# A fused transformer block on eight cores: Hadamard butterfly on the activations in place of the weights, and an oscillator whose first stage has no phi

## The chip, the cores and the metric

One Trainium2 chip, all 8 cores, each with one sequence of the batch (256 tokens of 512 channels) and its own copy of the weights. The cores don't talk to each other. The time is the device time of the slowest core in microseconds; a run is one launch. Engines: TensorE (PE, with its weight loads PEld), VectorE (DVE), ScalarE (ACT), GpSimd (POOL), SyncE (SP, which issues the DMAs).

## The reference

```python
# L0 cond: an oscillator, 256 time steps of RK4, state q, p of 512 numbers per sequence
def deriv(q, p, drive):                      # 4 times in a step
    dq = q - q ** 3 / 3 - p + drive + tanh(q) @ coupling.T + bias
    dp = 0.08 * (q + 0.7 - 0.8 * p)
# q, p clipped to +-20 after each step; the q of each step is the token's row
# L0 ffn: x + fwht(silu(h @ W1.T) * (h @ W3.T)) @ W2.T, 2048 hidden, fwht over the 2048 / sqrt(2048)
# L1 cond: attention with 16 heads over those rows;  L1 ffn: 8 experts, top 2, added to x
```

## The kernel before

Four parts run one after the other on each core: `oscillator`, `ffn`, `attention`, `experts`. The diff touches the first two and `build`, which lays out the buffers and issues the loads.

**The oscillator** is a chain. A step t has four stages s. In each, ScalarE reads the state from PSUM and takes `tanh` and `square` in two halves of two columns (L364, L367); VectorE forms `Tl`, the tanh less the step's rounded `Th` (`delta`, L554), and the cubic term (`cube`, or `cubic` in stage 0, L585); TensorE adds 16 tiles of coupling times `Tl` into the state in PSUM (`couple`, L203: a weight tile of 128 x 128 and 48 equal columns each) and corrects it by the change of the cubic term, `phi`, through a float16 identity (L208). The last add of a half (`state_ready`) releases ScalarE for the next stage. `phi` is a difference to what the seed of the state already holds: `seed` writes the other PSUM bank from the terms known so far. In stage 0 that is a guess (`base`, made by GpSimd at L726 from the last cube and `line`), and `diff` (L590) corrects its linear part: so TensorE adds `diff` and `phi` for each half, behind all 16 tiles.

Between the stages TensorE also multiplies the coupling with `Th` of the next step (`couple_main`, L236: 32 tiles of 64 columns, split over stages 0 to 2 by `MAIN`), and fills what is left with matmuls on zeros (`warm_up`, L249: 256 columns in stage 0, 384 and 256 in stage 3) or with work for the ffn.

**Work for the ffn inside the oscillator** has fixed places by step number. ScalarE and VectorE split the up weights into a high and a low float16 half (one quarter tile a step, from step 2 for 128 steps). VectorE does the butterfly of the Hadamard transform over the 16 units of `w_down` (`butterfly`, L484: 4 levels x 2 x 32 column groups = 256 pieces, two a step in `spare` at stages 0 and 1, from step 4), and `w_down` is split after it (step 133 on). From step 130 the ffn itself is worked on for tokens 0 to 127 (one unit of 128 hidden every 4 steps: projection, gate, hidden, transform by the 128 x 128 Hadamard matrix, down product), from step 203 for tokens 128 to 191. Every piece of VectorE's is called in `spare(t, s)`, ahead of the stage's `seed` in stages 1 and 2 and behind it in stage 0.

**Order.** Each engine runs its own list in order; semaphores connect them. SyncE's list is `prefetch`: coup, drive, the first up tiles, a quarter of `w_down`, then an up tile every 8 steps, the rest of `w_down` (3 MB) behind tile 2, and after the last tile x and the weights for attention.

**The ffn part** does tokens 192 to 255, 64 columns wide, as a pipeline over the 16 units (projection, transform of unit c - 2, down product of unit c - 4). GpSimd meanwhile prepares attention's weights (`prepare`, L1401 to L1417). Attention and experts are not touched.

Of the kernel before, what the change touches and what calls it, by code (L numbers as in the profile page):

```python
# [6 lines left out]
ALU = mybir.AluOpType  # L7
# [45 lines left out]
LEVELS = 4  # L53
BUTTERFLY = 2 * LEVELS
GROUPS = 32
FIRST_GROUPS = 8
COLS = D // GROUPS

EARLY = 128
UP_FIRST = 2  # L60
GATE_FIRST, GATE_EVERY = 130, 4
LATER = 192
LATER_FIRST, LATER_EVERY = 203, 3
SPLIT_FIRST = 133
DOWN_FIRST = 138
# [17 lines left out]
def oscillator(nc, drive, cond, bias, coup, ident, X, prefetch, RD, in_down, stage, in_up, WU, wu_lo, had, mix0, mixL, WD, acc0):  # L83
    with ExitStack() as ctx:
# [11 lines left out]
        coupS = RD[:, :, D - P:D]  # L96
        Dr = RD[:, :, D - P - S * DC // HC:D - P].rearrange("p a (t k) -> p a t k", k=DC)
        CW = sb("CW", [P, 2, DC, D], F16)
        identS = sb("identS", [P, P])
        ID = sb("ID", [P, P], F16)  # L100
# [8 lines left out]
        start_q, start_n = sb("start_q", [P, DC]), sb("start_n", [P, DC])  # L109
# [7 lines left out]
        line, base, before = sb("line", [P, DC]), sb("base", [P, DC]), sb("before", [P, DC])  # L117
        hadS, HAD = sb("hadS", [P, P]), sb("HAD", [P, P], F16)
        thS, gated = sb("thS", [P, EARLY]), sb("gated", [P, EARLY])
        hf, hid = sb("hf", [P, EARLY]), sb("hid", [P, 2, EARLY], F16)  # L120
        level = sb("level", [P, 2, HC, COLS])

# [8 lines left out]
        base_ready, before_ready, w_ready, r_ready = (sem("base_ready"), sem("before_ready"), sem("w_ready"), sem("r_ready"))  # L131
        dve_own, pool_own = sem("dve_own"), sem("pool_own")
        wu_hi, x_ready = sem("wu_hi"), sem("x_ready")
        level_own, wd_hi, wd_lo = sem("level_own"), sem("wd_hi"), sem("wd_lo")
# [17 lines left out]
        def tile_of_up(t):  # L152

            n = t - UP_FIRST
            return divmod(n, 4) if 0 <= n < 8 * HC else None

        def gate_at(t):

            if 0 <= t - GATE_FIRST < GATE_EVERY * HC:
                return divmod(t - GATE_FIRST, GATE_EVERY)  # L160
            if 0 <= t - LATER_FIRST < LATER_EVERY * HC:
                n, at = divmod(t - LATER_FIRST, LATER_EVERY)
                return HC + n, at
            return None, None

        def gate_end_at(t):

            if 0 <= t - GATE_FIRST - GATE_EVERY < GATE_EVERY * HC:
                return divmod(t - GATE_FIRST - GATE_EVERY, GATE_EVERY)
            if 0 <= t - LATER_FIRST - LATER_EVERY < LATER_EVERY * HC:  # L170
                n, at = divmod(t - LATER_FIRST - LATER_EVERY, LATER_EVERY)
                return HC + n, at
            return None, None

        def tokens(n):
            return EARLY if n < HC else LATER - EARLY

        def mixed(n, part):
            return mix0[:, n, part] if n < HC else mixL[:, n - HC, part, 0:LATER - EARLY]
# [5 lines left out]
        @block.sync  # L185
        def _(sp):
            sp.dma_start(coupS, coup.rearrange("p (a n) -> p a n", n=P)).then_inc(in_coup, 16)
            sp.dma_start(condS[:], cond).then_inc(in_small, 16)
            sp.dma_start(biasS[:], bias).then_inc(in_small, 16)
            sp.dma_start(identS[:], ident).then_inc(in_small, 16)  # L190
            sp.dma_start(hadS[:], had).then_inc(in_had, 16)
            sp.dma_start(Dr, drive.rearrange("p (a t) k -> p a t k", a=HC)).then_inc(in_drive, 16)
            prefetch(sp)

        @block.tensor
        def _(pe):
            def couple(t, s):

                g, par = STAGES * t + s, s % 2

                def tile(m, k):
                    o = m % 2 * LANE
                    return pe.matmul(state[:, 2 * par + m // 2, o:o + WARM], CW[:, 0, k, m * P:(m + 1) * P],  # L203
                                     Tl[:, par, k:k + 1].to_broadcast([P, WARM]), start=False, stop=False,
                                     skip_group_check=True)

                def add(changes, h):
                    return pe.matmul(bank_half(par, h), ID[:], changes[:, half[h]], start=False, stop=False,  # L208
                                     skip_group_check=True)
# [9 lines left out]
                for h, rest in enumerate((((0, 2), (0, 3), (1, 2), (1, 3)),  # L219
                                          ((3, 1), (2, 2), (2, 3), (3, 2), (3, 3)))):  # L220
                    for m, k in rest:
                        tile(m, k)
                    if s:
                        correct(h)
                if s == 0:
                    for h in range(2):
                        pe.wait_ge(diff_ready, 2 * t + h + 1)
                        add(diff, h)
                        correct(h)
# [18 lines left out]
            def warm_up(columns, t=0):  # L248
                return pe.matmul(acc0[:, 0:columns], zero[:, 0:P], zero[:, 0:columns], start=(t <= DOWN_FIRST),  # L249
                                 stop=True, skip_group_check=True)  # L250

            def project_early(n, first, last):

                w = tokens(n)
                products = [(which, wp, xp, k) for which in range(2) for wp, xp in ((0, 0), (1, 0), (0, 1)) for k in range(DC)]
                for i in range(first, last):
                    which, wp, xp, k = products[i]
                    ins = pe.matmul(gu_ps[:, which * w:(which + 1) * w], WU[:, n % HC, which, wp, k * P:(k + 1) * P],
                                    X[:, xp, k, 0:EARLY] if n < HC else X[:, xp, k, EARLY:LATER],
# [4 lines left out]
            def transform_early(n):  # L264
                w = tokens(n)
                pe.wait_ge(hid_ready, n + 1)
                pe.matmul(had_ps[:, 0:w], HAD[:], hid[:, 0, 0:w], start=True, stop=False)
                pe.matmul(had_ps[:, 0:w], HAD[:], hid[:, 1, 0:w], start=False, stop=True).then_inc(had_done, 1)

            def down_early(c, first, last):  # L270
# [1204 lines left out]
```

## Time and profile before

| | us |
|---|---|
| median of 3 runs | 1288.44 (1288.11 to 1289.21) |
| the profiled execution | 1287.98 |
| its span, slowest core (4) | 1286.2 |
| spans of the other cores | 1258.7 to 1278.9 |
| oscillator, core 4 (first to last tanh) | 15.0 to 1050.2 |
| ffn, core 4 | 1052.0 to 1079.3 |
| PE, DVE, ACT, POOL busy | 1220.1, 1195.7, 584.8, 500.0 |

The profile is of one execution, on its slowest core. Times run from the first instruction. An instruction's length holds its way through the engine, so two that follow each other overlap: VectorE's small ones are 0.15 us long and start 0.07 apart, TensorE's tiles are 0.18 long and start 0.026 apart. What counts on the chain is a start and what it waited for.

### The profile page before, as it was taken

What the parts mean: (1) busy time and instruction counts of PE and PEld (TensorE: products, weight loads), DVE (VectorE), ACT (ScalarE), POOL (GpSimd) and SP (SyncE); (2) the same over time, 40 slices, a digit from 0 to 9 for tenths busy, and PEclk for the clock granted to TensorE, in tenths of its full rate; (3) what the DMA queues carried; (4) which work ended last, traced back from release to release, by engine and by line L of the source; (5) the groups of instructions that cost most, each with busy time, mean ns of one, the idle gap of its engine ahead of it and who ended that gap; (6) DMA issues with size and microseconds to landing.
All of it is one profiled execution on the core that took longest, in us unless ns stands there. A gap on an engine that the chain in (4) does not pass through costs nothing. (4 is left out here: it accounts for less than half of the span.)

```text
span 1286.2 us, 83068 instructions; the slowest of 8 cores (1258.7 to 1286.2 us)
## 1 busy us (share of the span) xinstructions
PE 1220.1 (95%) x30947; PEld 1052.8 (82%) x30947; DVE 1195.7 (93%) x12548; ACT 584.8 (45%) x4663; POOL 500.0 (39%) x2362
## 2 busy tenths in 40 slices
PE   8989999999999998999999999999999997799898
PEld 5878888888888887899999999899999974466675
DVE  6989999999999999999999999999999985677797
ACT  4434444444444443444444444444444433576563
POOL 2434444444444444444444444444444451011100
PEclk9999999999999999999999999999999999555599
DMA  4120000000000002000000000000000001950000
GB/s 121 51 85 18 18 18 19 20 19 21 21 21 21 21 21 72 5 5 5 5 5 5 5 5 5 5 5 5 6 5 5 5 6 45 290 191 2 2 1 17
DMA packets 14951, 38.64 MB, mean 30 GB/s; under 512 B 3664, under 2 KB 10576, under 8 KB 13776
## 3 DMA queue, kind: packets, MB, share of 16 engines
q1 hardware_dynamic: 14544, 33.32, 8.6%
q8 instruction: 242, 3.96, 1.3%
q14 instruction: 165, 1.35, 0.3%
HBM read 30.70 MB, written 2.62 MB: 26 GB/s over the span
## 5 line engine op out<-in xcount | busy, mean ns | idle before, releaser
L203 PE MATMUL osc_state<-osc_Tl,osc_CW 128*128 128x48 f16 x16384 | 615.7, 184 | 30.1 <-issue 5.8
L203 PEld LDWEIGHTS osc_state<-osc_Tl,osc_CW 128*128 128x128 f16 x16384 | 505.8, 96 | 119.9 <-DVE osc_Tl L554 100.6
L364 ACT ACTIVATE osc_T<-osc_state 128x2 f32<-128x2 f32 x2046 | 328.9, 172 | 581.8 <-PE osc_state L208 581.8
L236 PE MATMUL osc_main<-osc_Th,osc_CW 128*128 128x64 f16 x8192 | 377.4, 193 | 3.8 <-DVE osc_CW L441 3.8
L208 PE MATMUL osc_state<-osc_phi,osc_ID 128*128 128x2 f16 x2048 | 330.8, 171 | 3.2 <-DVE osc_phi L563 1.7
L367 ACT ACTIVATE osc_square<-osc_state 128x2 f32<-128x2 f32 x2046 | 323.7, 167 | 0.0
L554 DVE TENSOR_TENSOR osc_Tl<-osc_T,osc_Th 128x2 f16<-128x2 f32 x2048 | 316.4, 159 | 7.6 <-ACT osc_T L364 7.2
L236 PEld LDWEIGHTS osc_main<-osc_Th,osc_CW 128*128 128x128 f16 x8192 | 312.3, 97 | 4.9 <-DVE osc_CW L441 4.3
L559 DVE SCALAR_TENSOR_TENSOR osc_cube<-osc_square,osc_state 128x2 f32<-128x2 f32 x1536 | 224.4, 148 | 0.0
L208 PEld LDWEIGHTS osc_state<-osc_phi,osc_ID 128*128 128x128 f16 x2048 | 196.2, 96 | 7.5 <-DVE osc_phi L563 3.2
L567 DVE SCALAR_TENSOR_TENSOR osc_R<-osc_state,osc_R 128x4 f32<-128x4 f32 x1536 | 186.0, 152 | 0.0
L721 POOL TENSOR_TENSOR osc_before<-osc_cube,osc_R 128x4 f32<-128x4 f32 x256 | 57.7, 225 | 260.7 <-DVE osc_R L567 260.7
L563 DVE TENSOR_TENSOR osc_phi<-osc_cube 128x2 f16<-128x2 f32 x1024 | 150.6, 152 | 0.0
L249 PE MATMUL acc<-osc_zero 128*128 128x256 f16 (+2 forms) x521 | 126.6, 301 | 0.0
L713 POOL TENSOR_TENSOR osc_R<-osc_q,osc_of_q 128x20 f32<-128x20 f32 x256 | 58.4, 228 | 128.2 <-DVE osc_phi L563 128.2
L570 DVE SCALAR_TENSOR_TENSOR osc_state<-osc_cube,osc_R 128x4 f32<-128x4 f32 x512 | 85.1, 166 | 2.7
L208 PE MATMUL osc_state<-osc_diff,osc_ID 128*128 128x2 f16 x512 | 86.0, 172 | 0.0
L726 POOL TENSOR_TENSOR osc_base<-osc_cube,osc_line 128x4 f32<-128x4 f32 x255 | 51.4, 202 | 82.8 <-DVE osc_cube L559 82.8
L590 DVE SCALAR_TENSOR_TENSOR osc_diff<-osc_q,osc_line 128x2 f16<-128x2 f32 x512 | 78.6, 154 | 0.0
L563 DVE TENSOR_TENSOR osc_phi<-osc_cube,osc_before 128x2 f16<-128x2 f32 x512 | 76.1, 154 | 2.4 <-issue 2.4
L579 DVE TENSOR_SCALAR osc_q<-osc_state 128x2 f32<-128x2 f32 x510 | 77.3, 152 | 0.0
L563 DVE TENSOR_TENSOR osc_phi<-osc_cubic,osc_base 128x2 f16<-128x2 f32 x512 | 75.4, 153 | 0.0
(181 smaller groups left out, 2097.7 us busy)
## 6 DMA issues: line engine op xcount, KB each, us to landing
stage<-w_up SPq DMA_DIRECT2D x16, 512.0 KB, 3.9
RU<-moe_up SPq DMA_DIRECT2D x4, 2048.0 KB, 23.2
RD<-moe_down SPq DMA_DIRECT2D x1, 4096.0 KB, 41.9
RD<-w_down SPq DMA_DIRECT2D x1, 3072.0 KB, 16.4
qk<-qkv_qkp SPq DMA_DIRECT2D x16, 128.0 KB, 2.4
RD<-coup SPq DMA_DIRECT2D x1, 1024.0 KB, 7.0
RD<-w_down SPq DMA_DIRECT2D x1, 1024.0 KB, 11.2
wst<-w_qkv SPq DMA_DIRECT2D x1, 768.0 KB, 8.5
```

The source lines that it names most:

```text
L203: return pe.matmul(state[:, 2 * par + m // 2, o:o + WARM], CW[:, 0, k, m * P:(m + 1) * P], Tl[:, par, k:k + 1].to_broadcast([P, WARM]), st ...
L208: return pe.matmul(bank_half(par, h), ID[:], changes[:, half[h]], start=False, stop=False, skip_group_check=True)
L236: ins = pe.matmul(main_ps[:, m * LANE:m * LANE + 64], CW[:, wp, k, m * P:(m + 1) * P], Th[:, t % 2, k:k + 1].to_broadcast([P, 64]), start= ...
L249: return pe.matmul(acc0[:, 0:columns], zero[:, 0:P], zero[:, 0:columns], start=(t <= DOWN_FIRST), stop=True, skip_group_check=True)
L364: act.activation(T[:, 1 + t % 2 if s == 0 else 0, half[h]], source(h), ACT.Tanh, scale=unit).then_inc(tanh_ready, 1)
L367: act.activation(square[:, half[h]], source(h), ACT.Square, scale=(FINE * unit ** 3 / 3) ** 0.5).then_inc(square_ready, 1)
L554: dve.tensor_tensor(Tl[:, s % 2, half[h]], T[:, 1 + t % 2 if s == 0 else 0, half[h]], Th[:, t % 2, half[h]], ALU.subtract).then_inc(delta_ ...
L559: return dve.scalar_tensor_tensor(cube[:, s % 2, half[h]], square[:, half[h]], -linear * UNIT[s - 1], bank_half(1 - s % 2, h), ALU.add, AL ...
L563: dve.tensor_tensor(phi[:, half[h]], now[:, half[h]], then[:, half[h]], ALU.subtract).then_inc(phi_ready, 1)
L567: return dve.scalar_tensor_tensor(halves(out), bank(1 - s % 2), factor * UNIT[s - 1], halves(row), ALU.mult, ALU.add)
L570: dve.scalar_tensor_tensor(bank(1 - s % 2), halves(now), -IDW, halves(rest), ALU.mult, ALU.add).then_inc(seed_ready, 1)
L590: dve.scalar_tensor_tensor(diff[:, half[h]], now_q[:, half[h]], -(DIFF + FINE) * UNIT[3], line[:, half[h]], ALU.mult, ALU.add).then_inc(di ...
```

## The change

In the oscillator:

- Stage 0 has no `phi`, no `base` and no guess. TensorE adds `cubic` itself, float32, through a float32 identity `ID32`, and then `diff`, for each half. The first half's adds now stand behind 13 tiles, the second's behind 16. The seed of stage 0's bank holds the linear guess alone (`late` from `line`).
- `couple_main` has 48 columns in place of 64, and `MAIN` is (0, 4, 18, 32) in place of (0, 6, 20, 32). All of `warm_up` is gone but the kicks before step 0.
- The butterfly on `w_down` is gone. `w_down` is loaded in 16 pieces into `stage_down` and split from step 4 on. The butterfly is done on the activations instead: three levels between gated units (`level_early`, `level_late`), the last per pair (`last_level`), then one transform for each pair of units. Gate jobs are 3 steps long in place of 4, jobs for tokens 128 to 191 take two units at once, and transforms and down products start at step 186.
- `spare` has no place in stage 0. The preparation for attention goes from GpSimd (in ffn) to ScalarE and VectorE in steps 80 to 104; its loads are issued behind up tile 8.

In the ffn part: all 16 projections first with three levels between the units, then for four groups of 4 units last level, split, transform (256 columns), split and 12 down products.

```diff
-WARM = 48
+TILE = 48
-MAIN = (0, 6, 20, 32)
+MAIN = (0, 4, 18, 32)
...
                 def correct(h):
-                    pe.wait_ge(phi_ready, 2 * g + h + 1)
-                    add(phi, h).then_inc(state_ready, 1)
+                    pe.wait_ge(phi_ready, 2 * (g - t - 1) + h + 1)
+                    add(ID, phi, h).then_inc(state_ready, 1)
+
+                def first_terms(h):
+                    pe.wait_ge(cubic_ready, 2 * t + h + 1)
+                    add(ID32, cubic, h)
+                    pe.wait_ge(diff_ready, 2 * t + h + 1)
+                    add(ID, diff, h).then_inc(state_ready, 1)
...
+                for m, k in ((0, 2), (0, 3), (1, 2), (1, 3)):
+                    tile(m, k)
+                if s:
+                    correct(0)
+                for m, k in ((3, 1), (2, 2)):
+                    tile(m, k)
+                if s == 0:
+                    first_terms(0)
+                for m, k in ((2, 3), (3, 2), (3, 3)):
+                    tile(m, k)
+                if s:
+                    correct(1)
+                else:
+                    first_terms(1)
...
-                if s == 0:
-                    for h in range(2):
-                        pe.wait_ge(diff_ready, 2 * t + h + 1)
-                        add(diff, h)
-                        correct(h)
...
-                    ins = pe.matmul(main_ps[:, m * LANE:m * LANE + 64], CW[:, wp, k, m * P:(m + 1) * P],
-                                    Th[:, t % 2, k:k + 1].to_broadcast([P, 64]), start=(n == 0),
+                    ins = pe.matmul(main_ps[:, m * LANE:m * LANE + TILE], CW[:, wp, k, m * P:(m + 1) * P],
+                                    Th[:, t % 2, k:k + 1].to_broadcast([P, TILE]), start=(n == 0),
...
-                    elif s < 3:
-                        warm_up(384, t)
-                    elif t < LAST:
+                    elif s == 3 and t < LAST:
                         fill_last(t)
...
                 own.wait(n)
                 cubic_of(0)
-                if t:
-                    dve.wait_ge(base_ready, t)
                 difference(0)
                 dve.wait_ge(q_ready, t + 1)
                 cubic_of(1)
-                dve.wait_ge(cubic_ready, 2 * t + 1)
-                change(cubic, base, 0)
                 difference(1)
-                dve.wait_ge(cubic_ready, 2 * t + 2)
-                change(cubic, base, 1)
...
-                spare(t, 0)
...
-                own.mark(dve.scalar_tensor_tensor(late[:], cube[:, 1], -IDW, main_sums, ALU.mult, ALU.add))
+                dve.wait_ge(line_ready, t + 1)
+                own.mark(dve.scalar_tensor_tensor(late[:], line[:], IDW, main_sums, ALU.mult, ALU.add))
...
+            def fill_first(t):
+
+                n, at = gate_job(t)
+                if n is not None:
+                    project(n, 8 * at, 8 * at + 4)
+                j, first, last = down_at(t, 0)
+                if j is not None:
+                    down_early(j, first, last)
+                n, at = late_job(t, 0)
+                if n is not None:
+                    project(n, 8 * at, 8 * at + 8)
...
+                load_down(1)
+                load_down(2)
                 for hc in range(2, HC):
                     eng.wait_ge(wu_lo, 8 * (hc - 1))
                     load_up(hc)
-                    if hc == 2:
-                        eng.dma_start(RD[:, :, first:D], d["w_down"][:, :, first:D]).then_inc(l0_down, 16)
+                    for c in (2 * hc - 1, 2 * hc):
+                        if c < HC:
+                            load_down(c)
+                    if hc == 8:
+                        eng.dma_start(wst[:], d["w_qkv"]).then_inc(in_att, 16)
...
+            for i in range(HC):
+                project(i)
+            transform(0)
+            transform(1)
+            for b in range(4):
+                down(b)
+                if b < 2:
+                    transform(b + 2)
...
+            for i in range(HC):
+                gated(i)
+                if i:
+                    levels(i - 1)
+                hidden(i)
+            levels(HC - 1)
+            last_level(0)
```

## Rows read from the trace of the kernel before

**Rows 1.** which engines are busy (the page): busy us (share), instructions.

```profile
PE 1220.1 (95%) x30947; PEld 1052.8 (82%) x30947; DVE 1195.7 (93%) x12548; ACT 584.8 (45%) x4663; POOL 500.0 (39%) x2362
```

**Rows 2.** line L610 in four windows: count, duration ns min/median/max, first and last start.

```profile
L610 DVE SCALAR_TENSOR_TENSOR osc_Th<-osc_T x11: 149/154/157, 41.2 to 87.3; 128x4 f16<-128x4 f32 x11
...
L610 DVE SCALAR_TENSOR_TENSOR osc_Th<-osc_T x108: 148/153/158, 91.4 to 528.7; 128x4 f16<-128x4 f32 x108
...
L610 DVE SCALAR_TENSOR_TENSOR osc_Th<-osc_T x71: 148/156/157, 561.0 to 839.8; 128x4 f16<-128x4 f32 x71
...
L610 DVE SCALAR_TENSOR_TENSOR osc_Th<-osc_T x50: 149/154/157, 843.8 to 1036.2; 128x4 f16<-128x4 f32 x50
```

**Rows 3.** instructions by time, a late step's stages 0, 1: start us, length us, what.

```profile
1043.11 0.17 ACT L364 ACTIVATE osc_T<-osc_state 128x2 f32<-128x2 f32 x1 [0.55 <-PE osc_state L208]
...
1043.54 0.57 PE L203 MATMUL osc_state<-osc_Tl,osc_CW 128*128 128x48 f16 x16
...
1043.62 0.15 DVE L585 SCALAR_TENSOR_TENSOR osc_cubic<-osc_square,osc_q 128x2 f32<-128x2 f32 x1
...
1043.68 0.15 DVE L590 SCALAR_TENSOR_TENSOR osc_diff<-osc_q,osc_line 128x2 f16<-128x2 f32 x1
...
1043.83 0.15 DVE L563 TENSOR_TENSOR osc_phi<-osc_cubic,osc_base 128x2 f16<-128x2 f32 x1
...
1044.04 0.18 PE L208 MATMUL osc_state<-osc_phi,osc_ID 128*128 128x2 f16 x1
...
1044.25 0.17 ACT L364 ACTIVATE osc_T<-osc_state 128x2 f32<-128x2 f32 x1 [0.75 <-PE osc_state L208]
...
1044.74 0.15 DVE L563 TENSOR_TENSOR osc_phi<-osc_cube 128x2 f16<-128x2 f32 x1
...
1045.17 0.17 ACT L364 ACTIVATE osc_T<-osc_state 128x2 f32<-128x2 f32 x1 [0.54 <-PE osc_state L208]
```

**Rows 4.** the same view, a step before 130, between stages 0 and 1.

```profile
500.52 0.17 ACT L364 ACTIVATE osc_T<-osc_state 128x2 f32<-128x2 f32 x1 [0.56 <-PE osc_state L208]
...
500.66 0.28 DVE L484 TENSOR_TENSOR osc_level<-osc_level 128x128 f32<-128x128 f32 x1
...
500.86 0.17 DVE L554 TENSOR_TENSOR osc_Tl<-osc_T,osc_Th 128x2 f16<-128x2 f32 x1
```

**Rows 5.** groups by line and shape: busy us, mean ns (core 3 first, then core 4).

```profile
L1041 PE MATMUL att_Tps<-idS,att_Pr 128*128 128x128 f32 x64 | 8.7, 280 | 3.7 <-ACT att_Pr L1073 3.7
...
L1041 PEld LDWEIGHTS att_Tps<-idS,att_Pr 128*128 128x128 f32 x64 | 6.9, 141 | 5.8 <-ACT att_Pr L1073 4.9 <-issue 0.9
L1050 PEld LDWEIGHTS att_Ops<-att_V,att_PT 128*128 128x128 f16 x64 | 2.7, 96 | 0.9 <-issue 0.9
...
L249 PE MATMUL acc<-osc_zero 128*128 128x256 f16 x335 | 91.0, 272 | 0.0
```

**Rows 6.** SyncE issues w_down; TensorE's waits in 60 to 80, in 486 to 496.

```profile
56.16 1.07 SPq L1441 DMA_DIRECT2D RD<-w_down  x1
...
PE osc_state L203 <- issue: 3.4, 1, 3.4
...
PE osc_state L203 <- issue: 2.4, 1, 2.4
```

**Rows 7.** instructions by time, ffn: first projection, slowed instruction, last products, residual.

```profile
1052.00 0.51 PE L774 MATMUL ffn_gate<-X,WU 128*128 128x64 f16 x12 [0.95 <-PEq L84]
...
1061.84 2.68 DVE L845 TENSOR_TENSOR ffn_hid<-ffn_hf,ffn_hid 128x64 f16<-128x64 f32 x1
...
1076.44 2.11 PE L789 MATMUL ffn_acc<-WD,mixL 128*128 128x512 f16 x9
...
1078.59 0.69 DVE L853 SCALAR_TENSOR_TENSOR x<-ffn_acc,xres 128x512 f32<-128x512 f32 x1 [1.46 <-PE ffn_acc L789]
```

**Rows 8.** busy by stretch: length, PE, PEld, DVE, ACT, POOL; then granted clock, DMA, GB/s.

```profile
1079.00:1084.00 5.00, 2.41 (x6) 0.89 (x7) 1.68 (x4) 1.15 (x2) 0.00 (x0) 0.76 0.00 0
...
1140.00:1200.00 60.00, 60.00 (x465) 39.11 (x465) 47.28 (x125) 41.52 (x71) 7.41 (x26) 0.50 0.04 18
```

More of the change, by code:

```diff
@@ new lines, in down_at, with early_levels @@
+def down_at(t, stage):
+    j, at = divmod(mix_place(t), 3)
+    if stage == 0:
+        j, first, last = j - 1, (3, 8, 11)[at], (4, 9, 12)[at]
+    else:
+        j, first, last = (j - 1, j - 1, j)[at], (4, 9, 0)[at], (8, 11, 3)[at]
+    return (j, first, last) if 0 <= j < HC // 2 and t < MIX_LATE else (None, 0, 0)
+def early_levels():
+    at, free = {}, 0
+    for i in range(HC // 2):
+        free = max(free, 8 * i + 4)
+        ops = [(0, 2 * i, minus) for minus in range(2)]
+        if i % 2:
+            ops += [(1, 2 * i - 2 + a, minus) for a in range(2) for minus in range(2)]
+        if i % 4 == 3:
+            ops += [(2, 2 * i - 6 + a, minus) for a in range(4) for minus in range(2)]
+        for n, op in enumerate(ops):
+            at[free + n] = op
+        free += len(ops)
+    return at
@@ L80, in wait, with oscillator @@
         self.eng.wait_ge(self.sem, n)
[L83 removed]
+def oscillator(nc, d, X, prefetch, flat, stage, in_up, WU, wu_lo, stage_down, in_down, WD, wd_lo, HAD, mix0, mixL, acc0,
+               wst, wsp, masks, b0S, negC, rst, rw, in_att, prep_lo):
     with ExitStack() as ctx:
@@ L116, in oscillator @@
         part, late = sb("part", [P, DC]), sb("late", [P, DC])
[L117 to L121, printed above, removed]
+        line, before = sb("line", [P, DC]), sb("before", [P, DC])
+        hadS = sb("hadS", [P, P])
+        thS, gated = sb("thS", [P, P]), sb("gated", [P, P])
+        hid = sb("hid", [P, 2, 2, P], F16)
+        mt = sb("mt", [P, 2, D])
         in_small, in_coup, in_drive, in_had = sem("in_small"), sem("in_coup"), sem("in_drive"), sem("in_had")
@@ L262, in project_early, with transform @@
                     ins.then_inc(gu_done, 1)
[L264 to L270, printed above, removed]
-                products = [(cols, hp, wp) for cols in range(2) for hp, wp in ((0, 0), (0, 1), (1, 0))]
+            def transform(j):
+                pe.wait_ge(hid_ready, 2 * j + 2)
+                if j == 0:
+                    pe.wait_ge(hf_ready, HC)
+                else:
+                    pe.wait_ge(mix_ok, 2 * j)
+                for side in range(2):
+                    o = slice(side * P, side * P + P)
+                    pe.matmul(had_ps[:, o], HAD[:], hid[:, side, 0], start=True, stop=False, skip_group_check=True)
+                    ins = pe.matmul(had_ps[:, o], HAD[:], hid[:, side, 1], start=False, stop=True, skip_group_check=True)
+                ins.then_inc(had_done, 1)
@@ L685, in _ @@
                 last_stage(t)
-            while own.level < BUTTERFLY * GROUPS:
-                butterfly()
             for h in range(2):
@@ new lines, in levels, with last_level @@
+            def levels(hc):
+                if hc % 2:
+                    level(0, hc - 1)
+                if hc % 4 == 3:
+                    level(1, hc - 3)
+                if hc % 8 == 7:
+                    level(2, hc - 7)
+            def last_level(b):
+                dve.wait_ge(lev_own, count[0])
+                for minus in range(2):
+                    to = b + 8 * minus
+                    dve.tensor_tensor(HT[0][:, to:to + 5:4], HT[1][:, b:b + 5:4], HT[1][:, b + 8:b + 13:4],
+                                      ALU.subtract if minus else ALU.add).then_inc(top_ready, 1)
```

668 lines of the change are left out of this document (354 added, 314 removed).

## The prediction

> **What bounds the kernel now.** I read the page's busy shares first, then the steps' lengths, then one step in order of time, then the stages behind the oscillator.
>
> PE and DVE both look full [rows 1], but with pipelined instructions that says nothing of who waits. The line that runs once in a time step (L610) gives the step's length [rows 2]: 46.1 us for 10 steps in the stretch with a stall, 437.3 us for 107 (4.09), 278.8 for 70 (3.98), 192.4 for 49 (3.93). 255 such steps are about 1035 of the 1286 us, so a hundredth of a microsecond in a step is 2.6 us.
>
> In one step [rows 3] stage 0 runs from the ScalarE tanh at 1043.11 to that at 1044.25, 1.14 us; stage 1 takes 0.92, and what is left of 3.93 is two stages of 0.93. Stage 0 is longer by 0.21 because of VectorE: TensorE starts its 16 tiles 0.43 after the tanh, 26 ns apart ((0.57 - 0.18)/15), and would be through at 0.84. It then still needs the correction phi, which VectorE issues only at 1043.83. From a start on VectorE to TensorE's add is 0.21 (1043.83 to 1044.04), and from that add to ScalarE's next tanh another 0.21 (1044.04 to 1044.25). Stage 1 is tight on both: its phi starts at 1044.74, 0.49 after the tanh, and can be added at 0.49 + 0.21 = 0.70, just when the eleventh tile is out (0.43 + 11 x 0.026 = 0.71).
>
> Up to step 130 stage 1 is longer still [rows 4]: tanh at 500.52, next at 501.57, so 1.05. VectorE's butterfly piece L484 stands between two stages, and the first delta starts 0.34 after the tanh instead of 0.21.
>
> **Stage 0 after the change.** Counted from the tanh. phi leaves VectorE, so only cubic and diff are waited for. cubic's first half starts at 0.51, diff's at 0.57 (1043.62, 1043.68): at TensorE by 0.72 and 0.78. TensorE has issued 13 tiles at 0.43 + 13 x 0.026 = 0.765, so now TensorE sets the time, with a float32 add, X long, and diff behind it: next tanh at 0.765 + X + 0.21. The second half is the real price: three tiles, a second float32 add, diff. Its tanh can start at 0.765 + X + 0.03 + 0.08 + X + 0.21 = 1.08 + 2X, where ScalarE alone would start it 0.15 after the first. It is late by e = X - 0.045. Stage 1 has no slack for that (above), so it becomes 0.92 + e. Stage 0 and 1 together: 0.975 + X + 0.92 + X - 0.045 = 1.85 + 2X, against 2.06 late in the oscillator and 2.19 before step 130. They break even at X = 0.105 and 0.17.
>
> **X, the float32 add.** Nothing in this trace multiplies in full float32. The nearest are the float32 transposes [rows 5], on core 3 at full clock. 128 float32 columns take 280 ns where 256 float16 columns take 272, so the moving operand goes through as two halves. Its weight load shows 141 ns against 96, so it holds the array 45 ns longer than a float16 load, which is itself hidden in the pitch of 25 ns; so 45 to 70, I take 56. The identity is float32 as well and full precision needs both its halves: two loads, the 2 columns themselves are nothing. X = 0.112. Bounds: 0.025 (as a float16 add) and 4 x 0.07 = 0.28 (a load for each of four products). I take 0.112 because the moving halves share one load in rows 5; the ends stay for the range.
>
> The Trainium skill, FP8 and Floating Point Precision, TensorE Precision Notes, says that a true FP32 matmul is four passes through the array. Rows 5 show two of them in a single weight load; whether the other two share one as well no row shows. With four loads X is 0.22; that is the first rival below.
>
> **The steps.** With X = 0.112 stage 0 is 1.085 and stage 1 0.985, in place of 1.14 and 0.92. With 2 x 0.93 a step is 3.93. VectorE's one piece of other work (0.28 us long, L484 in rows 4, and all new pieces are as wide) stands now only in stages 1 and 2, before the seed, where there was already one: cover 0.92 us of stage, seven or eight small instructions of 0.07 pitch, and it just fits. If it didn't, each would cost up to 0.13. Filler matmuls removed and main tiles 48 instead of 64 wide lie in TensorE's idle time, 0.42 after each tanh: nothing. New fills there (up to four 256-wide products, about 0.43) just fit in some 30 steps: at most 1 us, within rounding. GpSimd loses base (off the path) and VectorE reads line instead of cube for late, which is ready 0.3 us before.
> - steps 4 to 129: 126 x (4.06 - 3.93) = -16 (4.06 is 437.3 less some 3 us for the stall around 490, of which rows 6 show 2.4 as one wait, over 107)
> - steps 130 to 202: 73 x (3.98 - 3.93) = -4
> - steps 203 to 254: 0
>
> **Stalls and start.** The ten steps from 41.2 to 87.3 took 46.1 instead of 40.6, so 5.5 us are lost there, with a TensorE wait of 3.4 us put down to "issue" [rows 2, 6] just after the 3 MB load of w_down. I read it as instruction fetch behind that load. The change loads w_down in 256 KB pieces: -5. The other stall [rows 6] follows the loads for attention; these come at step 57 instead of 115, and it stays. coup and drive land in long rows instead of 512 and 256 B ones: -1, the conversions behind them stay.
>
> **The ffn stage.** Now 26.6 us from 1052.00 to the residual at 1078.59 [rows 7]. GpSimd's preparation runs there, and one VectorE instruction of 0.2 us takes 2.68 beside it; some 4 us are lost so, and are gone. But the pieces no longer overlap. All 16 projections first: 24 matmuls of 29 ns, 0.70 each, 11.2. The butterflies stand between gated and hidden on VectorE and hold up the projections: 2 more. Then a chain with TensorE idle: last projection's gate to hidden 0.7, three levels 1.7, last level 0.5, high 0.5, low 0.4, transform 0.4, high 0.4, low 0.45, so 5. Then 48 down products at 0.216 ((2.11 - 0.38)/8) and two transforms, 10.8. Together 29, 2.5 more. And the clock: after 3 us without matmuls the granted clock in 1079 to 1084 is 0.76 [rows 8]. After the new idle stretch the first down products will run at half clock, about +1.5. ffn: +4.
>
> **Sum.** -16 - 4 - 5 - 1 + 4 = -22. The profiled execution took 1287.98, its span 1286.2; that is 0.46 below the median of the runs, 1288.44. So 1266.
>
> **Rivals.**
> - Four weight loads to a float32 add: X = 0.224, so stage 0 and 1 grow by 2 x 0.112 in 252 steps, +56: 1322, slower. For it: nobody has to share loads, the transposes are another kind of matmul. Against it: rows 5. It decides above X = 0.155 (the sum -22 divided by 504, beyond 0.112). Chance 0.16.
> - The change between float16 and float32 costs something, or the load isn't hidden behind the tile before: X = 0.14, +14: 1280. For it: a float32 load is longer than a tile's pitch. Chance 0.20.
> - The float32 add is cheap, X = 0.07 (one load, the rest hidden): -21, 1245. Against it: 45 ns more in each load. Chance 0.06.
> - The clock. The filler matmuls are gone in all 256 steps. The oscillator has a granted clock of 1.00 now; in attention core 4 runs at 0.50 for 60 us [rows 8], with matmuls less dense. Should it fall, 48 columns take 40 ns instead of 26, 11 tiles ahead of each correction, 0.16 in 1022 stages: +165, 1430. Against it: core 3 runs in the same attention code at full clock (rows 5's lengths), and the tiles still come every stage. Chance 0.04. The Trainium skill, TensorE: Matmul & The Clock Gate, says that the throttled state is the default and activity releases it; core 4 after its idle time agrees (0.76).
>
> **Numbers.** The forecast has 0.54, its own range 1258 to 1274 (X from 0.10 to 0.125, fetch stalls and attention's clock some us either way; the cores' tails behind the ffn differ already). From 1244 to 1306 leaves out the four loads and the clock, 0.20. A measurement here tells 0.2%, 2.6 us, from nothing. Faster: forecast, the 1280 case nearly whole, the cheap one: 0.75. Same 0.04. Slower 0.21.
>
> **What would show it.** Right: ScalarE's first tanh of stage 1 at 1.08 to 1.09 after stage 0's, its second 0.21 after the first instead of 0.15; stage 1 at 0.98 in every step, early or late; in the float32 adds two weight loads each; from the 13th tile to diff about 0.14. L610 every 3.93 us throughout; no "issue" wait of 3 us before 90 us; ffn about 30 us with one TensorE gap of 4 to 5. Wrong: X away from 0.112 moves the time by 5 us for each 10 ns; a granted clock under 1.00 in the oscillator; stage 2 over 0.93, which would mean that VectorE's pieces don't fit.

## The result: 1338.5 us, slower where 1266 was forecast

| | before | after |
|---|---|---|
| median of the runs, us | 1288.28 (1287.81 to 1289.21, 4 runs) | 1338.47 (1335.02 to 1339.01, 4 runs) |
| spans of the cores, us | 1258.7 to 1286.2 | 1313.7 to 1337.2 |
| oscillator, first to last tanh, over the cores | 1030.4 to 1036.4 | 1075.4 to 1080.8 |
| ffn, first projection to residual | 26.6 | 32.9 to 35.2 |
| the rest of the core's time behind it | 185.1 to 207.6 | 185.4 to 208.7 |

The ratio is 1.0385, with a 95% interval from 1.0363 to 1.0408. Of the 50 us some 45 are in the oscillator and 6 to 9 in the ffn.

The page of the kernel after, its busy row and the groups of the new addition (busy us, mean ns, idle before):

```profile
PE 1238.4 (93%) x30922; PEld 1081.4 (81%) x30922; DVE 1176.6 (88%) x11878; ACT 607.8 (45%) x4616; POOL 437.1 (33%) x2097
...
L293 PE MATMUL osc_state<-osc_cubic,osc_ID 128*128 128x2 f32 x1024 | 176.6, 252 | 0.0
...
L293 PEld LDWEIGHTS osc_state<-osc_cubic,osc_ID 128*128 128x128 f32 x1024 | 153.8, 190 | 0.0
```

256 steps and two halves make 512 float32 additions, and there are 1024 of each: an addition is two passes with a weight load each. That is the count I had forecast. But one load shows 190 ns, where the transposes' float32 load showed 141 and a float16 one 96 [rows 5].

The line that runs once a step answers [rows 2]; it is L738 now, in nearly the same windows as its last three:

```profile
L738 DVE SCALAR_TENSOR_TENSOR osc_Th<-osc_T x103: 148/156/157, 91.1 to 524.4; 128x4 f16<-128x4 f32 x103
...
L738 DVE SCALAR_TENSOR_TENSOR osc_Th<-osc_T x67: 148/156/157, 563.1 to 839.8; 128x4 f16<-128x4 f32 x67
...
L738 DVE SCALAR_TENSOR_TENSOR osc_Th<-osc_T x46: 150/156/157, 848.1 to 1036.5; 128x4 f16<-128x4 f32 x46
```

433.3 us for 102 steps is 4.25, 276.7 for 66 is 4.19, 188.4 for 45 is 4.19. It was 4.09, 3.98 and 3.93, and the forecast had 3.93 for all three.

A late step in order of time, core 5 (start us, length us), as in [rows 3]. Stage 0 starts at the tanh of 1061.10:

```profile
1061.10 0.17 ACT L463 ACTIVATE osc_T<-osc_state 128x2 f32<-128x2 f32 x1 [0.54 <-PE osc_state L293]
...
1061.52 0.50 PE L288 MATMUL osc_state<-osc_Tl,osc_CW 128*128 128x48 f16 x13 [0.31 <-DVE osc_Tl L688]
...
1061.86 0.36 PE L293 MATMUL osc_state<-osc_cubic,osc_ID 128*128 128x2 f32 x2
1062.08 0.16 PE L293 MATMUL osc_state<-osc_diff,osc_ID 128*128 128x2 f16 x1
1062.11 0.23 PE L288 MATMUL osc_state<-osc_Tl,osc_CW 128*128 128x48 f16 x3
1062.18 0.36 PE L293 MATMUL osc_state<-osc_cubic,osc_ID 128*128 128x2 f32 x2
1062.28 0.17 ACT L463 ACTIVATE osc_T<-osc_state 128x2 f32<-128x2 f32 x1 [0.80 <-PE osc_state L293]
1062.40 0.17 PE L293 MATMUL osc_state<-osc_diff,osc_ID 128*128 128x2 f16 x1
...
1062.61 0.17 ACT L463 ACTIVATE osc_T<-osc_state 128x2 f32<-128x2 f32 x1
...
1062.80 0.21 POOL L846 TENSOR_TENSOR X<-osc_R,X 128x4 f16<-128x4 f32 x1
1062.81 0.20 DVE L688 TENSOR_TENSOR osc_Tl<-osc_T,osc_Th 128x2 f16<-128x2 f32 x1
...
1063.41 0.17 ACT L463 ACTIVATE osc_T<-osc_state 128x2 f32<-128x2 f32 x1 [0.57 <-PE osc_state L293]
```

From the first float32 pass to `diff` behind it is 1061.86 to 1062.08, so X is 0.22; in the second half it is 1062.18 to 1062.40, 0.22 again. Stage 0 ends 1.18 after its start, its second tanh comes 0.33 behind the first (1062.28 to 1062.61) where 0.15 is ScalarE's own, and stage 1 takes 1.13 (to 1063.41). Over all steps of this core, from the starts of the first tanh of each stage, the medians are 1.186, 1.134, 0.927 and 0.933, together 4.18. The kernel before has 1.140, 0.926 and 0.933 in stages 0, 2 and 3 on core 4; its stage 1 has two lengths, 1.048 up to step 129, where the butterfly stands in the way, and 0.917 from step 130. So stage 0 pays 0.046 in every step, stage 1 0.087 in the first half of them and 0.218 in the second, and the other two nothing: 126 x 0.133 + 126 x 0.264 = 50 us, of which fewer stalls give some back.

### The profile page after: what moved, and what is told of

The parts are those of the page before. It is cut to its first block and busy times, and to the rows that moved or that the text cites. A ratio compares the mean times of both kernels' runs of the same rounds, so it can differ in the third digit from the quotient of the medians.

```text
span 1337.2 us, 82034 instructions; the slowest of 8 cores (1313.7 to 1337.2 us)
## 1 busy us (share of the span) xinstructions
PE 1238.4 (93%) x30922; PEld 1081.4 (81%) x30922; DVE 1176.6 (88%) x11878; ACT 607.8 (45%) x4616; POOL 437.1 (33%) x2097
## 5 line engine op out<-in xcount | busy, mean ns | idle before, releaser
L288 PE MATMUL osc_state<-osc_Tl,osc_CW 128*128 128x48 f16 x16384 | 705.9, 184 | 62.7 <-DVE osc_Tl L688 54.1
L288 PEld LDWEIGHTS osc_state<-osc_Tl,osc_CW 128*128 128x128 f16 x16384 | 552.6, 96 | 144.5 <-DVE osc_Tl L688 85.2
L688 DVE TENSOR_TENSOR osc_Tl<-osc_T,osc_Th 128x2 f16<-128x2 f32 x2048 | 331.5, 165 | 72.7 <-ACT osc_T L463 47.5
L330 PE MATMUL osc_main<-osc_Th,osc_CW 128*128 128x48 f16 x8192 | 329.2, 183 | 3.4 <-DVE osc_CW L553 2.4
L330 PEld LDWEIGHTS osc_main<-osc_Th,osc_CW 128*128 128x128 f16 x8192 | 264.2, 96 | 4.1 <-DVE osc_CW L553 2.9
L293 PE MATMUL osc_state<-osc_phi,osc_ID 128*128 128x2 f16 x1536 | 252.4, 171 | 1.0 <-DVE osc_phi L697 0.4
L293 PE MATMUL osc_state<-osc_cubic,osc_ID 128*128 128x2 f32 x1024 | 176.6, 252 | 0.0
L293 PEld LDWEIGHTS osc_state<-osc_cubic,osc_ID 128*128 128x128 f32 x1024 | 153.8, 190 | 0.0
L293 PEld LDWEIGHTS osc_state<-osc_phi,osc_ID 128*128 128x128 f16 x1536 | 147.7, 96 | 1.8 <-DVE osc_phi L697 1.8
L830 POOL TENSOR_TENSOR osc_W<-osc_M,osc_of_m 128x16 f32<-128x16 f32 x256 | 55.2, 216 | 168.3 <-DVE osc_M L804 158.0
L293 PEld LDWEIGHTS osc_state<-osc_diff,osc_ID 128*128 128x128 f16 x512 | 93.1, 182 | 0.0
```

The costliest lines, as they stand in the source:

```text
L288: return pe.matmul(state[:, 2 * par + m // 2, o:o + TILE], CW[:, 0, k, m * P:(m + 1) * P], Tl[:, par, k:k + 1].to_broadcast([P, TILE]), st ...
L293: return pe.matmul(bank_half(par, h), identity[:], values[:, half[h]], start=False, stop=False, skip_group_check=True)
L330: ins = pe.matmul(main_ps[:, m * LANE:m * LANE + TILE], CW[:, wp, k, m * P:(m + 1) * P], Th[:, t % 2, k:k + 1].to_broadcast([P, TILE]), st ...
L688: dve.tensor_tensor(Tl[:, s % 2, half[h]], T[:, 1 + t % 2 if s == 0 else 0, half[h]], Th[:, t % 2, half[h]], ALU.subtract).then_inc(delta_ ...
```

## The experiments

Stage lengths below are medians over the steps, taken from the starts of ScalarE's tanh in the core named or, without one, alike in all cores within 0.008. The kernel before, run beside e1 to e4, took 1286.5 us; beside e5 to e8 it took 1289.2 and beside e9 to e12 1286.2.

### The two halves of the change, apart

**The cubic term in float16**

```diff
-        square = sb("square", [P, DC])
+        square = sb("square", [P, 2, DC])
...
+        cubic16 = sb("cubic16", [P, DC], F16)
...
-                    add(ID32, cubic, h)
+                    add(ID, cubic16, h)
...
+                full_cubic()
```

> The changed kernel, but TensorE adds the cubic term of stage 0 in float16 through the float16 identity (VectorE writes it in float16 first and again in float32 behind the difference, for the third stage). Theory 1 (the float32 addition holds TensorE for 0.224 us, two passes of 112 ns, instead of the 0.112 that I had taken): the addition becomes one pass near 25 ns, stage 0 goes from 1.186 to about 0.98, and stage 1, which waits for TensorE's second addition, from 1.134 to 0.92 to 0.96; a step takes 3.76 to 3.82 instead of 4.18, so the oscillator is 92 to 105 us shorter and the kernel takes 1233 to 1247 us. Theory 2 (what made it slower is the rest of the change: the missing filler columns, the new placing of the feed-forward's pieces, instruction fetch, GpSimd's work beside VectorE): only what the pass itself is shorter, at most 0.05 us a step, comes off, and it takes 1325 us or more.

Measured: 1232.38 us (1231.73 to 1232.61), ratio to before 0.9584 (0.9556 to 0.9611). Stages 0.998, 0.917, 0.926, 0.933: a step 3.774. Theory 1 holds, the time a shade under its range. The step line, now L747, on core 3:

```profile
L747 DVE SCALAR_TENSOR_TENSOR osc_Th<-osc_T x115: 151/155/159, 91.2 to 524.3; 128x4 f16<-128x4 f32 x115
```

433.1 us for 114 steps is 3.80. The type of the added term, with one more small VectorE instruction behind it for the float32 copy, takes 106 us off the changed kernel and makes it 4.2% faster than the kernel before. How far the float16 rounding moves the results was not measured.

**Stage 0 alone, in the kernel before**

> The kernel before with nothing changed but stage 0: the float32 cubic term through the float32 identity and no phi; its fillers, its placing of the feed-forward and its Hadamard over rows stay. Theory 1: stage 0 at 1.18 and stage 1 at 1.13 as in the changed kernel, a step 4.15 to 4.20 instead of 4.035, +30 to +43 us, and the end (26.6 us from the first projection to the residual) as before: 1318 to 1332 us. Theory 2: 1275 to 1295 us, since what made it slower is elsewhere.

Measured: 1336.64 us (1333.99 to 1341.13), ratio 1.0389 (1.0357 to 1.0422). Stages 1.187, 1.134, 0.927, 0.933, the same as in the full change (up to step 129 stage 1 is at 1.10 in six cores and 1.14 in two); ffn 26.55. Theory 1 holds for the steps; its time was 5 us short, since the core that ended last also lost more to stalls in its first 130 steps, which are 4.26 long (by the count below) beside a sum of medians of 4.18.

```profile
L610 DVE SCALAR_TENSOR_TENSOR osc_Th<-osc_T x102: 145/156/157, 93.9 to 524.5; 128x4 f16<-128x4 f32 x102
```

**Everything but stage 0**

> The changed kernel with stage 0 of the kernel before (phi, base and the difference); the Hadamard over units, the missing fillers and the new placing stay. Theory 1: stage 0 at 1.14 and stage 1 at 0.92 to 1.04, a step 3.93 to 4.04, and the feed-forward at the end 6 to 8 us longer than before: 1266 to 1297 us. Theory 2: 1325 us or more.

Measured: 1264.9 us (1261.97 to 1268.79), ratio 0.9831 (0.9799 to 0.9862). Stages 1.140, 0.917, 0.926, 0.933, a step 3.916, and the time is 1 us under theory 1's range; oscillator 1006.9 to 1012.2; ffn 32.8 to 35.2. The step line, by the same windows:

```profile
L741 DVE SCALAR_TENSOR_TENSOR osc_Th<-osc_T x111: 148/156/157, 92.3 to 526.7; 128x4 f16<-128x4 f32 x111
...
L741 DVE SCALAR_TENSOR_TENSOR osc_Th<-osc_T x71: 148/156/157, 561.9 to 837.5; 128x4 f16<-128x4 f32 x71
```

434.4 for 110 steps is 3.95, 275.6 for 70 is 3.94: the 3.93 of the forecast. This half of the change brings 21.6 us, by the interval 18 to 26.

**The float16 stage 0 in the kernel before**

> The kernel before with a stage 0 without phi whose cubic term is added in float16. Theory 1: steps as in the changed kernel with the float16 addition, 3.76 to 3.86, with the kernel before's shorter end: 1228 to 1245 us, up to 8 us under its counterpart made from the changed kernel, unless the stalls at steps 41 to 87 stay and cost 5 of them. Theory 2: 1270 us or more.

Measured: 1261.42 us (1261.07 to 1264.46), ratio 0.9822 (0.9781 to 0.9863). The time lies between the two theories. Steps 130 to 202 are 3.85 and those from 203 on 3.80, as theory 1 had it, but steps 16 to 129 are 4.00 to 4.02, because stage 1 is 1.12 there. VectorE's piece between stages 0 and 1 is still in place, and with a shorter stage 0 it stands in the way for longer.

**What follows from the four.** Without the Hadamard half, stage 0 in float32 costs 50.1 us (1336.64 less 1286.5); with it, 73.6 (1338.47 less 1264.9). Seen the other way, the Hadamard half is worth 21.6 us beside the old stage 0, 29.0 beside the float16 one (1261.42 less 1232.38), and nothing beside the float32 one (1336.64 against 1338.47). A late second tanh and a VectorE piece ahead of the first delta both hold up stage 1, side by side, and only the later of the two counts: with both (e2) stage 1 is 1.10 to 1.14 up to step 129, with the late tanh alone (the kernel after) 1.134, with the piece alone (before) 1.048.

### What a float32 pass costs

**Six series of matmuls on constants ahead of step 0**

> The changed kernel with six series of matmuls on constants between the kicks and step 0, whose starts in the trace give what one matmul holds TensorE: 24 with the float16 identity and 2 columns, 24 each with the float32 identity and 2, 32 and 128 float32 columns, 24 with 32 of its weight columns and 2 moving ones, and 12 pairs of one float16 and one float32 with 3 columns. Theory 1 (a float32 addition is two passes and each costs a load that nothing hides): 25 ns for the float16 one, 224 for the float32 one with 2 columns, the same 224 with 32 columns and with fewer weight columns, and 249 for a pair. Rival a (I had the load right at 56 ns a pass, and the rest is the change between the two types, once in and once out): 112 in the series of float32 alone and 249 in the pairs. Rival b (the cost goes with the columns, four products of them): near 224 at 2, and 0.4 us or more at 128. Some 24 x 5 x 0.2 = 25 us more in all, in the start.

Measured: 1379.53 us, one run, 41 more than the kernel after, where 25 were expected; the series ran from 18 to 50 us, in part at half clock.

Each source line is one series. On core 1 (busy us, mean length in ns): two in windows at full clock, one at half, and the narrow weights, all at full clock:

```profile
L430 PE MATMUL acc<-osc_identS 128*128 128x2 f32 x18 | 2.1, 251 | 0.0
...
L434 PE MATMUL acc<-osc_identS 128*128 128x128 f32 x20 | 2.4, 275 | 0.0
...
L432 PE MATMUL acc<-osc_identS 128*128 128x32 f32 x11 | 2.5, 401 | 0.0
...
L436 PE MATMUL acc<-osc_identS 128*32 128x2 f32 x48 | 1.7, 171 | 0.0
```

From start to start (core 1, full clock): the float16 matmul 25 ns; a float32 pass 111 or 112 ns with 2 columns, and 111 or 112 with 128 columns; 31 or 32 ns with a quarter of the weight columns. At half clock a pass is 213 or 214, with 2, 32 or 128 columns (the series with 32 ran at half clock throughout). In the pairs at full clock, the float16 matmul and two passes are 248 or 249. So of what was varied the price of a float32 pass hangs on the width of the weights, and up to 128 moving columns are free; there is nothing extra for the change of type (rival a) and nothing by columns (rival b). One step of theory 1 missed: I wanted the narrow weights to cost as much as the wide ones.

The same series show something I hadn't asked for. The windows of core 1 (length, busy of PE, PEld, DVE, ACT, POOL, then granted clock):

```profile
18.00:19.10 1.10, 1.10 (x27) 0.75 (x25) 0.00 (x0) 0.00 (x0) 0.00 (x0) 1.00 0.00 0
19.10:24.00 4.90, 4.90 (x45) 4.90 (x41) 0.00 (x0) 0.00 (x0) 0.00 (x0) 0.82 0.00 0
24.00:36.80 12.80, 12.80 (x62) 12.80 (x62) 0.00 (x0) 0.00 (x0) 0.00 (x0) 0.50 0.00 0
36.80:43.50 6.70, 6.70 (x49) 6.61 (x49) 0.00 (x0) 0.00 (x0) 0.00 (x0) 0.81 0.01 2
43.50:45.10 1.60, 1.60 (x49) 1.57 (x48) 0.00 (x0) 0.00 (x0) 0.00 (x0) 1.00 0.00 0
```

TensorE never pauses, yet while it runs float32 passes of 2 and 32 columns it falls to 1.2 GHz (0.50), and it comes back to 2.4 GHz during those with 128 columns, in cores 0 and 5 too; in the pairs it falls again. The next two runs bear on it.

**Two float32 additions a half, then the same with fillers**

```diff
+        none = sb("none", [P, DC])
...
+                    add(ID32, none, h)
                     add(ID32, cubic, h)
...
+            dve.memset(none[:], 0.0)
```

> The changed kernel with one more float32 addition (of zeros) ahead of each half's in stage 0. Theory 1: 0.224 us more for each half, so stage 0 goes from 1.186 to 1.41 and stage 1, which starts that much later on its second half, from 1.134 to 1.36; a step 4.63, 256 of them +115 us: near 1453 us. Rival (the time goes in the change from float16 to float32 weights, or in waiting for cubic): the second addition costs the 0.025 to 0.11 of a pass, +13 to +57 us: 1351 to 1395.

Measured: 1625.24 us (1624.4 to 1632.44), beyond both theories. Of core 4's stages, those that ran wholly at full clock are 1.410, 1.321, 0.926 and 0.933. So stage 0 does grow by the 0.224 of theory 1, and the step at full clock is 4.59. But those wholly at half clock are 2.010, 1.797, 1.253 and 1.307, 6.37 a step, and of the 273 windows of 5 us in its oscillator 90 are at 0.50 from end to end, 91 at 1.00 and the rest between. Two windows of core 4:

```profile
155.00:160.00 5.00, 5.00 (x99) 4.87 (x100) 3.20 (x33) 1.59 (x13) 1.12 (x6) 0.50 0.13 13
...
150.00:350.00 200.00, 188.59 (x3937) 180.74 (x3937) 144.56 (x1552) 75.44 (x623) 57.22 (x276) 0.62 0.09 27
```

```diff
                     if s == 0:
                         fill_first(t)
+                        warm_up(256, t)
...
                     elif s == 3 and t < LAST:
                         fill_last(t)
+                        warm_up(384, t)
+                        warm_up(256, t)
```

> The changed kernel with two float32 additions a half, as run before (1625 us, with the granted clock at 0.50 in over a third of the oscillator), and with filler matmuls as in the kernel before: 256 columns in stage 0 and 640 in stage 3 of every step. Theory (float32 additions of 2 columns keep TensorE busy without keeping its clock; fillers give it back): granted clock 1.00 nearly throughout, steps 4.59 as in the full clock stretches of that run: 1440 to 1455 us. Rival (the float32 passes themselves bring the clock down, by what they draw): no better than 1600.

Measured: 1450.97 us, one run, with steps of 4.59 in the medians of all cores. The same stretch, core 6:

```profile
150.00:350.00 200.00, 195.57 (x5051) 174.07 (x5051) 167.07 (x1936) 86.47 (x773) 72.21 (x348) 1.00 0.12 34
```

The filler theory holds and its rival falls: the same float32 passes run at full clock once wide matmuls on zeros stand between them. The Trainium skill, TensorE: Matmul & The Clock Gate, What's actually happening, says that the throttled state is the default and activity releases it. The rows of these two stretches agree as far as they go, in that added matmuls gave the clock back: in both TensorE is busy nearly all the time (188.6 and 195.6 of 200 us), and the one with 896 more wide columns a step has the full clock. In the kernel after itself, with one float32 addition and no fillers, this cost little. Its clock is at half for 7 to 24 us in all of a core's oscillator (7 to 14 in the kernel before), a few microseconds at a time, as here on core 5:

```profile
95.00:100.00 5.00, 4.37 (x126) 4.03 (x127) 4.49 (x54) 2.14 (x19) 1.86 (x10) 1.00 0.18 54
100.00:105.00 5.00, 4.73 (x112) 4.38 (x112) 4.42 (x48) 2.18 (x18) 1.83 (x9) 0.68 0.01 3
105.00:110.00 5.00, 4.69 (x112) 4.47 (x112) 3.97 (x43) 2.18 (x18) 1.42 (x7) 0.64 0.01 3
```

### The rest of stage 1

> The changed kernel with GpSimd's two instructions on the finished row (cast and rest for the float16 halves of x) behind its other work of the step in place of ahead of it. It tests the 0.04 us of stage 1 that the float32 additions don't explain: the delta of the second half takes 197 ns there instead of some 150 while GpSimd's subtraction runs. Theory (the two engines disturb each other): stage 1 goes from 1.134 to 1.09 to 1.10, some 10 us less in all, 1327 to 1332. Rival (it is TensorE's order or the second tanh alone): stage 1 stays at 1.13, 1335 to 1341.

Measured: 1329.03 us, one run. Stage 1 is 1.098 in place of 1.134. That is 0.917, which it has where nothing is late (e3), plus e = 0.171, plus 0.01. So the 0.036 were GpSimd's subtraction beside VectorE's delta (L846 and L688 in the step above, from 1062.80 and 1062.81, 0.21 and 0.20 long). With the subtraction moved, the same delta on core 5 is 0.16 long, in the median of all steps as here:

```profile
1062.67 0.16 DVE L688 TENSOR_TENSOR osc_Tl<-osc_T,osc_Th 128x2 f16<-128x2 f32 x1
```

It costs something only because stage 0's second half is late: in e1, with GpSimd's work left where it was, stage 1 is 0.917. Most other deltas of a step also run beside some work of GpSimd's and stay at 0.16, so which pairs disturb each other, and why, stays open. Stages 0 and 2 are unchanged; stage 3 is 0.96 in place of 0.93 from step 130 on, so the move itself costs some 3 us.

### The float16 kernel once more, and its ffn

> The changed kernel with the cubic term in float16, as run before (1232 us), on this chip again for comparison with the next: 1229 to 1236 us.

Measured: 1234.13 us (a repeat of e1; no fillers in it).

The edit of the next run, on top of this float16 kernel:

```diff
+                    elif s < 3:
+                        warm_up(384)
                     elif s == 3 and t < LAST:
...
             for i in range(HC):
                 project(i)
+            for _ in range(30):
+                pe.matmul(had_ps[1][:, 0:Q], HAD[:], WD[:, 0, 0, 0:Q], start=True, stop=True)
             transform(0)
```

> The changed kernel with the float16 cubic term, and filler matmuls in two places where TensorE's clock was granted at half: 384 columns in stages 0 to 2 of the last time step, and 30 of 256 columns (3.2 us at full clock) in the idle time between the last projection and the first transform of the ffn part. Theory (the 12 first projections and the first down products ran at half clock because TensorE had done little ahead of them): projections and down products start at full clock, 12 down products in 2.7 us instead of 4.1 to 4.6; the ffn part goes from 31.6 to 34.4 us to 30 to 32: 1229 to 1231 us against 1232.4. Rival: the clock falls at that place whatever TensorE does, or the fillers run at half clock themselves and last longer than the gap (6 us): 1232 to 1236.

Measured: 1231.17 us (1225.47 to 1234.79), ratio 0.9544 (0.9507 to 0.9581). The part itself went as the theory said: 30.5 us in all eight cores, where e1 has 31.6 to 34.4. For comparison, the ffn of the kernel after (core 5): first projections, the gap, the first 24 down products:

```profile
1095.58 0.80 PE L906 MATMUL ffn_gate<-X,WU 128*128 128x64 f16 x12 [0.95 <-PEq L158]
...
1110.67 0.51 PE L906 MATMUL ffn_up<-X,WU 128*128 128x64 f16 x12
1114.90 0.28 PE L914 MATMUL ffn_had<-ffn_hid,HAD 128*128 128x256 f16 x1 [3.72 <-DVE ffn_hid L1004]
...
1116.23 4.08 PE L921 MATMUL ffn_acc<-WD,mixL 128*128 128x512 f16 x12
...
1120.37 2.75 PE L921 MATMUL ffn_acc<-WD,mixL 128*128 128x512 f16 x12
```

and here with fillers (core 6):

```profile
995.92 0.51 PE L920 MATMUL ffn_gate<-X,WU 128*128 128x64 f16 x12 [0.95 <-PEq L158]
...
1010.19 3.44 PE L942 MATMUL ffn_had<-WD,HAD 128*128 128x256 f16 x30
1014.08 0.28 PE L928 MATMUL ffn_had<-ffn_hid,HAD 128*128 128x256 f16 x1 [0.46 <-DVE ffn_hid L1020]
...
1015.41 2.76 PE L935 MATMUL ffn_acc<-WD,mixL 128*128 128x512 f16 x12 [0.20 <-DVE mixL L1025]
```

12 projections go from 0.80 to 0.51 and 12 down products from 4.08 to 2.76. In the kernel's own time 1 to 4 us of one part can't be told apart from e1: the intervals overlap.

**Fillers ahead of attention**

> The kernel of the run before, and 76 more filler matmuls of 256 columns (8.2 us at full clock) in the 9 us in which TensorE waits for q and k to come back from memory ahead of attention's first head. In the profile of the float16 kernel the slowest cores run the heads at half clock, about 90 us instead of 70, and their whole time behind the ffn is 206 us instead of 186. Theory (a core that starts the heads at half clock can stay there, since its TensorE work is float32 transposes): with a full clock at the start no core does, and the slowest core ends like the others: 1210 to 1216 us. Rival (the heads' own work sets it): 1228 to 1234, as without.

Measured: 1236.79 us (1235.27 to 1239.01), ratio 0.9607 (0.9575 to 0.9638): the theory falls, and so does the rival's range, by 3 us. Core 6: the fillers, then windows around the start of the heads (1048.59), soon after it, and in them:

```profile
1038.54 10.12 PE L1238 MATMUL att_Tps<-wsp 128*128 128x256 f16 x76 [4.21 <-PEq L1073]
...
1045.00:1050.00 5.00, 4.42 (x37) 3.23 (x34) 0.98 (x3) 0.25 (x1) 0.00 (x0) 1.00 1.01 321
...
1055.00:1060.00 5.00, 4.00 (x17) 2.33 (x15) 3.87 (x10) 3.51 (x6) 0.00 (x0) 0.50 0.97 313
...
1090.00:1110.00 20.00, 20.00 (x156) 13.16 (x155) 16.13 (x42) 13.70 (x25) 2.59 (x9) 0.50 0.01 2
```

The fillers give the heads a full clock at their start, and within 10 us it is gone. They ran partly at half clock (10.1 us where 8.2 was expected); the slow cores now take 213.5 us behind the ffn instead of 206 to 209. Why some cores recover in the heads and some don't stays open.

### The butterfly piece between stages 0 and 1

> The kernel before with its butterfly piece of stage 0 moved behind stage 2's own work, in steps 4 to 129 (stage 2 then has two pieces). Theory (the piece of 0.28 us holds up stage 1's first delta, which costs the 0.12 to 0.13 us that stage 1 is longer in these steps): stage 1 goes from 1.04 to 0.92, stage 2 from 0.93 to 0.93 to 1.05; if stage 2 hides its second piece the kernel takes 1271 to 1276 us. Rival (something else makes stage 1 long): stage 1 stays at 1.04, 1286 to 1292 us.

Measured: 1285.86 us, one run, no different from the kernel before. Stage 1 is 0.917 and stage 2 0.926, as hoped, and stage 3 is 1.10 in steps 16 to 129 in place of 0.933. A step of core 3, the piece, then the tanh and the first delta of stage 3:

```profile
501.01 0.28 DVE L484 TENSOR_TENSOR osc_level<-osc_level 128x128 f32<-128x128 f32 x1
501.08 0.17 ACT L364 ACTIVATE osc_T<-osc_state 128x2 f32<-128x2 f32 x1 [0.54 <-PE osc_state L208]
...
501.49 0.15 DVE L554 TENSOR_TENSOR osc_Tl<-osc_T,osc_Th 128x2 f16<-128x2 f32 x1
...
502.19 0.17 ACT L364 ACTIVATE osc_T<-osc_state 128x2 f32<-128x2 f32 x1 [0.71 <-PE osc_state L208]
```

The first delta comes 0.41 after the tanh instead of 0.20. The piece did make stage 1 long, but moving it here only moves the cost; no other place was tried. The changed kernel has one piece fewer in a step, and in e3, without it, all of stages 1 to 3 are short.

## Why the prediction was wrong, step by step

- **X, the float32 add: the step that failed.** Taken as 0.112, measured 0.224. The structure was right (two loads, moving columns free), the size of one pass was not: 112 ns, where I took 56 from the float32 transposes. I had taken a difference of two lengths, 141 less 96 ns, for the time by which a load holds TensorE longer. That was wrong twice. The load of a true float32 multiplication is another one, 190 ns long. And what holds TensorE is read from starts: on core 3 of the kernel before, at full clock, the transposes of one run start 109 ns apart, the first two 164:

```profile
1120.90 1.09 PE L1041 MATMUL att_Tps<-idS,att_Pr 128*128 128x128 f32 x8 [0.82 <-ACT att_Pr L1073]
```

The float16 fillers of 256 columns in e9 start 109 apart as well ((3.44 - 0.28)/29), so this row leaves open whether columns or load set the 109; it did not bound the load at 70. The Trainium skill, FP8 and Floating Point Precision, TensorE Precision Notes, has four passes for a true FP32 matmul; the trace shows two, each twice as long as I priced it, so X is what four at my price come to, 0.224. I had given that sum a chance of 0.16 and reasoned it away with rows of another instruction.
- **Stage 0 = 0.765 + X + 0.21.** With the measured X it gives 1.199; it was 1.186. With float16 (X = 0.025) it gives 1.00; e1 has 0.998. The form holds.
- **e = X - 0.045.** It gives 0.179; measured 0.171 (the second tanh is 0.323 behind the first in the median, less ScalarE's 0.152). Stage 1 = 0.92 + e gives 1.10; e7 has 1.098. In the kernel after, 0.036 more: GpSimd's work, a collision that I hadn't looked for, some 9 us (252 x 0.036).
- **Steps 4 to 202, -20 with X neutral.** e3 keeps the old stage 0, and has 1264.9 us and steps of 3.92; the forecast of this half with an unchanged stage 0 was the same 1266. The steps held. That the total came within 1 us is in part luck: by the traces the oscillator lost 24 us where I had 26, and the ffn took 7 more where I had 4. My sum compared whole stages and never asked what each half of the change brings. With X as it is, the late second tanh and the piece lie side by side, and what the Hadamard half saves comes to nothing (e2 against after).
- **Stalls, -5.** The stall between 63 and 78 us is gone. Others came in its place: the first 130 steps of the kernel after are 4.21 to 4.24 long against a median of 4.18, partly at a granted clock of 0.64 to 0.68 (rows above). Added up over a core, what its stages lie more than 0.06 us above their medians is 5.9 to 12.1 us after and 10.3 to 15.2 before, 9.4 and 12.9 in the mean of the cores, so 3 to 4 of the 5 were gained.
- **ffn, +4.** It is +6.3 to +8.6. At full clock e9 has 30.5, all that I gave it with the loss by the clock; of the 1.5 over my 29, 1.1 are the projections (14.3 us to their end against 13.2). The clock itself costs 2.4 to 4.7 here instead of 1.5, as it is at half at the first projections too: the fillers that kept it up ahead of them are gone.
- **The clock as a rival (0.04).** It happened here only for 7 to 24 us of a core's oscillator, but it is one float32 addition away (e6), and with that addition fillers of the kind that the change removes hold it off (e11). "The tiles still come every stage" was no argument against it: they come in e6 too.
- **The rival with X = 0.224** gave 1322. Its price came true, its mechanism in part: not four loads but two long ones. Of the 16 us it lacks 9 are GpSimd's, 2 to 5 the ffn's and 1 to 2 the stalls'; stages 0 and 1 were otherwise some 3 shorter than its sum, so 4 to 7 I can't place.

## What to carry to other kernels

In these runs a true float32 matmul cost by its weight columns, even for 2 moving columns: with 128 of them each of its two passes held TensorE four and a half times as long as a float16 matmul. On a latency chain, ask whether the term needs it: here the same addition in float16 changed +50 us into -54. Price an operation by the distance between starts in rows of that same operation, not by the lengths of another's, and when two parts of a change act on the same wait, take the later of them, not the sum.

## What the runs showed of the hardware

- A float32 pass holds TensorE 112 ns at full clock for 128 weight columns and 32 ns for 32 (25 ns for a float16 matmul with 128), and as long with 2 moving columns as with 128 (e5).
- TensorE's clock fell to 1.2 GHz while it was 100% busy, in narrow float32 passes, and stayed at 2.4 GHz with wide float16 matmuls on zeros between them: 1625 us against 1451 (e5, e6, e11).
- A 4-column subtraction of GpSimd stretched one of VectorE's that starts within 0.01 us of it from 0.16 to 0.20 us; others beside GpSimd's work stayed at 0.16 (e7 and the kernel after).
